# Gated cross attention with an MX-quantised feed-forward: weights rounded by TensorE instead of GpSimd, pairs as the innermost layout step, and a new order of all queues

## The chip, the cores and the metric

The kernel runs on the 8 cores of one Trainium2 chip, each core on its own two batch entries; nothing is exchanged between cores. The metric is the device time of the slowest core in microseconds (us). Each core has a tensor engine (PE, with its weight loads as PEld), a vector engine (DVE), a scalar engine (ACT), GpSimd (POOL) and a queue that starts transfers (SP).

## The reference

For each of 16 batch entries, `x` and `ctx` are 128 rows by 256 columns.

1. `x` is layer-normalised over its 256 columns. `phi` (64 x 128) and `g` project the normalised x, `theta` projects ctx. Scores are 256 x 256, softmax over the last axis, and the result weights `g`. That gives `t_x` (64 x 256), which is normalised with one mean and one variance over all its elements, scaled by gamma and beta, passed through relu and projected by `out_w` (128 x 64). `ctx` is added, the sum is multiplied by `tanh(g_xattn)` and added to x.
2. The new x is layer-normalised again and goes through a gated feed-forward: `gate` and `up` (1024 x 256 weights), `silu(gate) * up`, then `down` (256 x 1024). Activations and weights of all three products are quantised to MX blocks of 32 elements: the block's largest absolute value gives a power of two, each element is rounded to a tiny float relative to it (one fractional mantissa bit for weights, three for activations), and clipped.

```python
amax = max(|x| in the block of 32);  scale = 2 ** (floor(log2(amax)) - 2)
q = round_to_tiny_float(x / scale), clipped to +-6 (weights) or +-7.5 (activations)
out = q_act(silu(q_act(x) @ q_w(gate).T) * (q_act(x) @ q_w(up).T)) @ q_w(down).T
```

## The kernel before, in words

All sizes fit on the chip at once: rows of x and ctx lie in the 128 partitions, two entries side by side (`xin`, `cin`). The 786,432 weights are six groups of 128 x 1024 float32 values (`wraw`), groups 0 to 3 for gate and up, groups 4 and 5 for down. The order of every engine's instructions is written out by hand at the end of that engine's block, and semaphores tie the engines together; an engine works strictly down its list.

**Weights.** Each group goes through this chain. ACT takes scaled absolute values (`weight_abs`, L282). DVE takes the block maxima (`weight_max`, L421: a reduction of 1024 values to 32, whose inner step is 8 elements, since the 8 blocks lie interleaved), masks the exponent (`weight_power`, L427), scales it (`weight_base`, L433) and takes `wm`, the larger of absolute value and base (`weight_m`, L439). GpSimd then rounds with two passes over the group: `weight_shift` (L224, wt = wm - wraw, in float32) and `weight_round` (L230, wround = wm - wt, in bf16, where the loss of low bits does the rounding). DVE clips with two passes (`weight_min` L446 and `weight_max_bound` L452) against bounds that ACT wrote (`weight_bounds`, L287 and L288). PE transposes eight 128 x 128 pieces (L727) and ACT copies them out of PSUM (`weights_out`, L319 and L323).

**Attention.** DVE and GpSimd normalise x (GpSimd does the power of -0.5 in `inverse_root`, L216), PE projects phi, theta and g, scores follow, DVE takes row maxima (L471), ACT exponentials with their sums, DVE the reciprocals (L475), ACT multiplies the probabilities by them (`normalise`, L308), PE transposes the result with the float32 identity (L705), ACT copies (L313), and PE forms t_x (L711). Statistics go through a product with a matrix of averages (L716). `latent_norm` (L493, L495) ends in `hlat`, and L741 adds the projected result to the accumulated x and ctx (L736, L737).

**Feed-forward.** DVE takes the statistics of the new x (L499 to L512), ACT applies them and writes `raw_x` in interleaved block order (`apply_x2`, L350), DVE quantises (L517 to L532), PE transposes tokens and forms gate and up (L759) for two halves of 512 by two entries, k = 0 to 3. ACT takes silu (L338), DVE multiplies (L567), takes maxima two k at a time (L517), GpSimd divides (`inner_divide`, L234), DVE clips and rescales (L529, L532), PE transposes (L782) and multiplies by the down weights (L793). The last of these four transposes is copied by DVE (`last_inner_out`, L562), the others by ACT. DVE adds to x2 (L670) and SP stores.

**Transfers.** SP issues x in two parts, the attention's parameters, weight group 0, ctx, groups 1 to 5, and gamma with beta.

**Idle products.** `idle_products` (L678) multiplies a zero matrix by itself and stores into a bank that nobody reads; 35 of them stand at eight places of PE's list.

Of the kernel before, what the change touches and what calls it, by code (L numbers as in the profile page):

```python
# [7 lines left out]
NCORES = 8  # L8
P = 128
B = 2  # L10
T = 256
# [13 lines left out]

# [10 lines left out]

ROUND_BASE = 2.0 ** 22
BASE_MARGIN = 1 + 2.0 ** -7

WARM_UP = (10, 2, 1, 5, 6, 1, 8, 2)

PARTS = ((0, 1), (2, 3))

def gated_cross_attention_mx_ffn(nc, xc, cc, par, ln, wts, y):
    stack = ExitStack()
    with stack:
# [7 lines left out]
        xin, cin = sb("xin", [P, B, T]), sb("cin", [P, B, T])  # L64
        param = sb("param", [P, N_PARAM])
# [8 lines left out]
        ident, ident16, avg = sb("ident", [P, P]), sb("ident16", [P, P], BF16), sb("avg", [P, P])  # L74
# [9 lines left out]
        nmax, rsum, rinv = sb("nmax", [P, B, HT]), sb("rsum", [P, B, HT]), sb("rinv", [P, B, HT])  # L84
        prob, probT = sb("prob", [P, B, HT, T]), sb("probT", [P, B, HT, T])
# [4 lines left out]
        gctx, x2 = sb("gctx", [P, B, T]), sb("x2", [P, B, T])  # L90
# [5 lines left out]
        wamax, wpow = sb("wamax", [P, GROUPS, GB]), sb("wpow", [P, GROUPS, GB])  # L96
        wbase, wbound = sb("wbase", [P, GROUPS, GB], BF16), sb("wbound", [P, 2, GROUPS, GB], BF16)
        wabs, wm = sb("wabs", [P, GROUPS, GE], BF16), sb("wm", [P, GROUPS, GE], BF16)
        wt, wround = sb("wt", [P, GROUPS, GE]), sb("wround", [P, GROUPS, GE], BF16)
        wclip, wq = sb("wclip", [P, GROUPS, GE], BF16), sb("wq", [P, GROUPS, GE], BF16)  # L100
# [7 lines left out]
        amax_x, pow_x, recip_x = sb("amax_x", [P, B, NX]), sb("pow_x", [P, B, NX]), sb("recip_x", [P, B, NX])  # L108
        amax_i, pow_i, recip_i = sb("amax_i", [P, HALVES, NI]), sb("pow_i", [P, HALVES, NI]), sb("recip_i", [P, HALVES, NI])
        scale_x, scale_i = sb("scale_x", [P, B, NX], BF16), sb("scale_i", [P, HALVES, NI], BF16)  # L110
# [5 lines left out]

# [12 lines left out]
        ps_xT = [transposed(0, HT), transposed(6, HT)]  # L131
        ps_g, ps_mom, ps_tx = ps[:, 1, 0:T], ps[:, 1, 0:2], ps[:, 1, T:2 * T]
        ps_sc = ps[:, 2:4, :].rearrange("p b (t s) -> p b t s", t=HT)
        ps_pT = ps[:, 4:6, :].rearrange("p b (h t) -> p b h t", h=HT)
        ps_wT = [transposed(bank, 2 * UNITS) for bank in (7, 1, 7, 1, 7, 1)]
        ps_gate, ps_up = [ps[:, 2 + n, :] for n in range(2)], [ps[:, 4 + n, :] for n in range(2)]
        ps_iT = [transposed(bank, HC) for bank in (6, 4, 2, 3)]
        ps_dn = [ps[:, bank, 0:T] for bank in (0, 7)]

        x_in = [sem(f"x_in{b}") for b in range(B)]
        c_in, param_in, ln_in = sem("c_in"), sem("param_in"), sem("ln_in")
# [8 lines left out]
        score_mm, max_ok, exp_ok, rinv_ok, norm_ok = sem("score_mm"), sem("max_ok"), sem("exp_ok"), sem("rinv_ok"), sem("norm_ok")  # L151
# [4 lines left out]
        gctx_ok, out_gated_ok, x2_ok = sem("gctx_ok"), sem("out_gated_ok"), sem("x2_ok")  # L156
# [3 lines left out]
        w_abs, w_amax, w_pow, w_base, w_m = sem("w_abs"), sem("w_amax"), sem("w_pow"), sem("w_base"), sem("w_m")  # L160
        w_t, w_round, w_bound, w_clip, w_q = sem("w_t"), sem("w_round"), sem("w_bound"), sem("w_clip"), sem("w_q")
        wT_mm, wT_ok = sem("wT_mm"), sem("wT_ok")
# [7 lines left out]
        iqT_mm, iqT_ok, iqT_last_ok, down_mm, y_ok = sem("iqT_mm"), sem("iqT_ok"), sem("iqT_last_ok"), sem("down_mm"), sem("y_ok")  # L170
# [3 lines left out]
        def spread(scale, units):  # L174

            return scale.rearrange("p (u n) -> p u n", n=NB).unsqueeze(2).broadcast_to([P, units, MXB, NB])

        def elements(t):

            return t.rearrange("p (u w n) -> p u w n", w=MXB, n=NB)  # L180

        def blocks(t):

            return t.rearrange("p (u w n) -> p u n w", w=MXB, n=NB)
# [3 lines left out]
        @block.sync  # L188
        def _(sp):
            for b in range(B):  # L190
                sp.dma_start(xin[:, b, :], xc[:, b, :]).then_inc(x_in[b], 16)
            sp.dma_start(param[:], par).then_inc(param_in, 16)
            sp.dma_start(wraw[:, 0, :], wts[0]).then_inc(w_in[0], 16)
            sp.dma_start(cin[:], cc).then_inc(c_in, 16)
            for g in range(1, GROUPS):
                sp.dma_start(wraw[:, g, :], wts[g]).then_inc(w_in[g], 16)
            sp.dma_start(lnp[:], ln).then_inc(ln_in, 16)
            for t in range(B):
                sp.wait_ge(y_ok, t + 1)
                sp.dma_start(y[:, t, :], x2[:, t, :]).then_inc(y_out, 16)  # L200
            sp.wait_ge(y_out, 16 * B)

        @block.gpsimd
        def _(pool):
            g_ = nc.gpsimd
            g_.memset(neg_half[:], -0.5).then_inc(const_ok, 1)
            g_.memset(ident[:], 0.0).then_inc(zeroed, 1)
            g_.memset(ident16[:], 0.0).then_inc(zeroed, 1)
            pool.wait_ge(zeroed, 2)
            for m in (ident, ident16):  # L210
                g_.affine_select(out=m[:], in_=m[:], compare_op=ALU.not_equal, fill=1.0, base=0,
                                 pattern=[[-1, P]], channel_multiplier=1).then_inc(ident_ok, 1)
# [4 lines left out]

            first, second, whole = slice(0, 1), slice(1, 2), slice(0, 2)

            def weight_shift(g, halves):  # L220

                pool.wait_ge(w_m, g + 1)
                at = slice(halves.start * GE // 2, halves.stop * GE // 2)
                g_.tensor_tensor(wt[:, g, at], wm[:, g, at], wraw[:, g, at],  # L224
                                 ALU.subtract).then_inc(w_t, halves.stop - halves.start)

            def weight_round(g):

                pool.wait_ge(w_t, 2 * g + 2)
                g_.tensor_tensor(wround[:, g, :], wm[:, g, :], wt[:, g, :], ALU.subtract).then_inc(w_round, 1)  # L230

            def inner_divide(k):
                pool.wait_ge(i_recip, next(n for n, ks in enumerate(PARTS) if k in ks) + 1)
                g_.tensor_tensor(elements(q8_i[:, k, :]), elements(raw_i[:, k, :]), spread(recip_i[:, k, :], HI // T),  # L234
                                 ALU.mult, saturate=False).then_inc(i_q8, 1)
# [8 lines left out]

            pool.wait_ge(ln1_ve, 1)
            inverse_root(rstd1[:], ve1[:], B).then_inc(ln1_rstd, 1)

            pool.wait_ge(c_in, 16)
            pool.wait_ge(tanh_ok, 1)  # L250
            g_.tensor_scalar(gctx[:], cin[:], bias_out, tanh_g[:, 0:1], ALU.add, ALU.mult).then_inc(gctx_ok, 1)
            weight_shift(0, whole)
            weight_round(0)
            weight_shift(1, whole)
            weight_round(1)
            weight_shift(2, whole)
            latent_root()
            weight_round(2)
            weight_shift(3, first)
            x2_root()  # L260
            weight_shift(3, second)
            weight_round(3)
            weight_shift(4, whole)
            weight_round(4)
            weight_shift(5, whole)
            weight_round(5)
            for k in range(HALVES):
                inner_divide(k)
# [586 lines left out]
```

## Time and profile before

| what | value |
|---|---|
| time, three runs | 76.12, 76.53, 77.36 us, median 76.53 |
| profiled execution, slowest core (7) | 74.2 us from first to last instruction; its own device time is not given, so the median minus this span, 2.3 us, stands for what lies around it |
| other cores' spans | 72.3 to 74.2 us |
| busy: DVE, PE, POOL, ACT | 59.4, 43.7, 36.6, 31.2 us |
| bytes moved | 4.39 MB, nearly all in the first 18 us |
| mean granted PE clock by die | 0.712 and 0.720 of full speed |

In a timeline a merged line may stand for several instructions; "x8" is their number and the second column the time from the first's start to the last's end.

### The profile page before, as it was taken

To read this page: it belongs to the slowest core of one execution; us is meant where nothing else is said; L and a number is where in the kernel's file an instruction comes from. 1 tells how busy PE (TensorE), PEld (TensorE's weight loads), DVE (VectorE), ACT (ScalarE), POOL (GpSimd) and SP (SyncE) were. 2 spreads that over 40 slices of the span, in tenths; PEclk is the share of its full clock that TensorE was granted. 3 is DMA by queue.
4 is the path that set the end of the run, shared out by engine and by line. 5 is a ranking of instruction groups with operands and counts; after the bars stand their busy time and mean duration, and the time that the engine had idled before them with its cause. 6 is when DMAs were issued, how large, how long until landed. Compare 5 with 4: busy or idle time off the path is not lost.

```text
span 74.2 us, 658 instructions; the slowest of 8 cores (72.3 to 74.2 us)
## 1 busy us (share of the span) xinstructions
PE 43.7 (59%) x189; PEld 23.1 (31%) x189; DVE 59.4 (80%) x90; ACT 31.2 (42%) x67; POOL 36.6 (49%) x30
## 2 busy tenths in 40 slices
PE   3995069940579997004999025189763923069950
PEld 1322018630355184002622022123430502056720
DVE  3243299999999999799899999993699999993150
ACT  6003279566599499100239001454473600526000
POOL 5030043992994900893199997009930586900000
PEclk9999955555555589995556975555599999755589
DMA  0979989981000000000000000000000000000004
GB/s 10 185 188 214 329 245 329 318 328 63 0 0 0 0 0 4 0 0 4 0 0 9 0 0 0 0 0 0 0 0 0 0 0 0 0 0 0 0 0 141
DMA packets 1875, 4.39 MB, mean 59 GB/s; under 512 B 208, under 2 KB 848, under 8 KB 1872
## 3 DMA queue, kind: packets, MB, share of 16 engines
q1 hardware_dynamic: 1872, 4.36, 20.8%
q8 instruction: 1, 0.02, 0.1%
q14 instruction: 2, 0.02, 0.1%
HBM read 4.10 MB, written 0.26 MB: 59 GB/s over the span
## 4 chain that ended last, share of the span: by engine, by line
DVE 55%; PE 14%; issue 11%; DMA 9%; ACT 4%; SPq 2%; POOL 1%; DVEq 0%
DVE wamax L421 13%; DMA wraw<-weights_dram 9%; DVE wclip L446 9%; DVE amax_i L517 5%; PE ps L759 5%; DVE wq L452 4%; PE ps L793 3%; DVE lnb L493 3%; DVE wbase L433 3%; DVE wm L439 3%; PE ps L782 3%; DVE qclip_i L529 2%; PE ps L741 2%; DVE hlat L495 2%; DVE pow_x L520 1%
## 5 line engine op out<-in xcount | busy, mean ns | idle before, releaser
L224 POOL TENSOR_TENSOR wt<-wm,wraw 128x1024 f32<-128x1024 bf16 (+1 forms) x7 | 14.1, 2008 | 8.4 <-DVE wm L439 8.4
L678 PE MATMUL ps<-warm 128*128 128x512 bf16 x35 | 13.9, 547 | 1.3 <-DVE warm L413 1.2
L421 DVE TENSOR_REDUCE wamax<-wraw 128x32 f32<-128x1024 f32 x6 | 12.0, 1998 | 2.8 <-DMA wraw<-weights_dram 2.8
L230 POOL TENSOR_TENSOR wround<-wm,wt 128x1024 bf16<-128x1024 bf16 x6 | 13.1, 2191 | 0.4
L727 PE MATMUL ps<-ident,wq 128*128 128x128 bf16 x48 | 5.0, 265 | 7.0 <-DVE wq L452 7.0
L234 POOL TENSOR_TENSOR q_i<-raw_i,recip_i 128x512 fp8e4<-128x512 f32 x4 | 5.6, 1416 | 4.9 <-DVE recip_i L523 4.9
L452 DVE TENSOR_TENSOR wq<-wclip,wbound 128x1024 bf16<-128x1024 bf16 x6 | 7.8, 1292 | 0.1
L319 ACT ACTIVATE wT_gu<-ps 128x1024 bf16<-128x1024 bf16 x4 | 4.1, 1016 | 7.8 <-PE ps L727 7.8
L282 ACT ACTIVATE wabs<-wraw 128x1024 bf16<-128x1024 f32 x6 | 6.2, 1048 | 2.7 <-DMA wraw<-weights_dram 2.7
L446 DVE TENSOR_TENSOR wclip<-wround,wbound 128x1024 bf16<-128x1024 bf16 x6 | 7.3, 1210 | 0.0
L727 PEld LDWEIGHTS ps<-ident,wq 128*128 128x128 bf16 x48 | 3.9, 122 | 9.7 <-DVE wq L452 9.1
L216 POOL TENSOR_TENSOR rstd<-ve,neg_half 128x2 f32<-128x2 f32 (+1 forms) x3 | 2.1, 713 | 9.6 <-DVE ve L487 4.1
L678 PEld LDWEIGHTS ps<-warm 128*128 128x128 bf16 x35 | 4.1, 129 | 7.7 <-issue 4.8
L759 PE MATMUL ps<-wT_gu,xqT 128*128 128x512 bf16 x16 | 5.5, 503 | 1.5 <-ACT wT_gu L319 1.1
L705 PE MATMUL ps<-ident,prob 128*128 128x128 f32 x8 | 2.2, 431 | 4.1 <-ACT prob L308 4.1
L741 PE MATMUL ps<-hlat,out_gated 64*128 64x256 f32 x4 | 1.2, 704 | 5.2 <-DVE hlat L495 5.2
L567 DVE TENSOR_TENSOR raw_i<-silu,ps 128x512 f32<-128x512 f32 x4 | 2.7, 684 | 1.9 <-PE ps L759 1.9
L439 DVE TENSOR_TENSOR wm<-wabs,wbase 128x1024 bf16<-128x1024 bf16 x6 | 4.1, 684 | 0.1
L517 DVE TENSOR_REDUCE amax_i<-raw_i 128x32 f32<-128x1024 f32 x2 | 4.0, 2003 | 0.0
L782 PE MATMUL ps<-ident,quant_i 128*128 128x128 bf16 x16 | 2.3, 311 | 2.5 <-DVE quant_i L532 2.5
L529 DVE TENSOR_SCALAR qclip_i<-q_i 128x512 bf16<-128x512 fp8e4 x4 | 3.7, 951 | 0.0
L793 PE MATMUL ps<-wT_down,iqT 128*128 128x256 bf16 x16 | 3.5, 391 | 0.0
(90 smaller groups left out, 76.9 us busy)
## 6 DMA issues: line engine op xcount, KB each, us to landing
wraw<-weights_dram SPq DMA_DIRECT2D x6, 512.0 KB, 9.7
xin<-x_dram SPq DMA_DIRECT2D x2, 128.0 KB, 2.3
cin<-ctx_dram SPq DMA_DIRECT2D x1, 256.0 KB, 6.9
lnp<-ln_dram SPq DMA_DIRECT2D x1, 256.0 KB, 11.7
y_dram<-x SPq DMA_DIRECT2D x2, 128.0 KB, 1.8
param<-param_dram SPq DMA_DIRECT2D x1, 163.0 KB, 3.9
```

The costliest lines, as they stand in the source:

```text
L224: g_.tensor_tensor(wt[:, g, at], wm[:, g, at], wraw[:, g, at], ALU.subtract).then_inc(w_t, halves.stop - halves.start)
L230: g_.tensor_tensor(wround[:, g, :], wm[:, g, :], wt[:, g, :], ALU.subtract).then_inc(w_round, 1)
L282: s.activation(wabs[:, g, :], wraw[:, g, :], ACT.Abs, scale=ROUND_BASE).then_inc(w_abs, 1)
L421: v.tensor_reduce(wamax[:, g, :], blocks(wraw[:, g, :]), AX.X, ALU.max, apply_absolute_value=True).then_inc(w_amax, 1)
L439: v.tensor_tensor(elements(wm[:, g, :]), elements(wabs[:, g, :]), spread(wbase[:, g, :], UNITS), ALU.max).then_inc(w_m, 1)
L446: v.tensor_tensor(elements(wclip[:, g, :]), elements(wround[:, g, :]), spread(wbound[:, 0, g, :], UNITS), ALU.min).then_inc(w_clip, 1)
L452: v.tensor_tensor(elements(wq[:, g, :]), elements(wclip[:, g, :]), spread(wbound[:, 1, g, :], UNITS), ALU.max).then_inc(w_q, 1)
L517: return v.tensor_reduce(amax, blocks(raw), AX.X, ALU.max, apply_absolute_value=True)
L678: t_.matmul(ps[:, bank, :], warm[:, 0:P], warm[:], start=True, stop=True)
L727: last = t_.transpose(ps_wT[g][:, (r * HT + h) * 2 + c, :], wq[:, g, at:at + P], ident16[:])
L759: last = t_.matmul(dst[t], xqT[:, t, h, :], wT_gu[:, m, h, n * HC:(n + 1) * HC, :], start=(h == 0), stop=(h == HT - 1))
L793: last = t_.matmul(ps_dn[t], iqT[:, k, c, :], wT_down[:, n * HC + c, :, :], start=(n == 0 and c == 0), stop=(n == NH - 1 and c == HC - 1))
```

## The change

Rounding of weights leaves GpSimd. `weight_abs` now scales by 4, `weight_base` is gone and its place in `weight_m` is taken by the upper bound, which DVE now writes (`weight_bound`); ACT writes only the lower one (`weight_minus`). Then PE adds three products into one bank for each half of a group, and ACT copies the sum to bf16:

```python
def weight_round(g, h):                     # TensorE, 12 times
    pe.wait_ge(w_m, g + 1)
    if g >= 1:
        pe.wait_ge(w_out, 2 * (g - 1) + h + 1)
    t_.matmul(ps_wr[h], ident[:], wraw[:, g, at], start=True, stop=False)       # float32
    t_.matmul(ps_wr[h], step_up[:], wm[:, g, at], start=False, stop=False)      # bf16, +2**20
    t_.matmul(ps_wr[h], step_down[:], wm[:, g, at], start=False, stop=True)     # bf16, -2**20
def weight_out(g, h):                       # ScalarE, 12 times
    act.wait_ge(w_mm, 2 * g + h + 1)
    s.activation(wround[:, g, h * HI:(h + 1) * HI], ps_wr[h], ACT.Copy)
```

The other parts:

- Layout: a block's 32 elements lie as 16 pairs instead of 32 single elements at a step of 8. Reductions read the pairs (`AX.XY`), scales are written twice (`paired`), and `apply_x2` writes pairs. The host prepares the weights in that order.
- `inner_divide` moves from GpSimd to DVE, four times. `last_inner_out` is gone; ACT copies the fourth transpose (`inner_out(3)`).
- `normalise` is gone. GpSimd multiplies the identity by the reciprocals and PE uses that as the moving operand of a real float32 product where it transposed before:

```python
def inverse_sums(b):                        # GpSimd
    pool.wait_ge(rinv_ok, b + 1)
    for t in range(HT):
        last = g_.tensor_scalar(inv_sum[:, b, t, :], ident[:], rinv[:, b, t:t + 1], None, ALU.mult)
    last.then_inc(inv_ok, 1)
```

- GpSimd also adds x and the gated ctx (`x_gctx`), so that `residual` has one float32 product for each entry and not two.
- Transfers: both parts of x in one; parameters and ctx in one (`row`), second in the queue ahead of all weights.
- Theta is projected before phi; both are copied whole. ACT's list starts `theta_out, weight_abs(0), phi_out`.
- PE has 10 idle products: 8 and 1 at the start, and 1 after the attention. In its list the roundings stand between the other steps:

```python
project_theta(); project_phi(); project_g(); scores()
weight_round(0, 0); weight_round(0, 1)
prob_transpose(0); prob_transpose(1); attend(0); attend(1)
idle_products(1, 7)
weight_round(1, 0); moments(); weight_round(1, 1)
weight_transpose(0); residual(); project_out()
weight_round(2, 0); weight_round(2, 1); weight_round(3, 0)
weight_transpose(1); weight_round(3, 1); tokens_transpose()
weight_round(4, 0); gate_up(0); gate_up(1); weight_round(4, 1)
weight_transpose(2); weight_round(5, 0); weight_transpose(3); weight_round(5, 1)
gate_up(2); gate_up(3); weight_transpose(4); inner_transpose(0)
weight_transpose(5); down(0); inner_transpose(1); down(1)
inner_transpose(2); inner_transpose(3); down(2); down(3)
```

- DVE's list is new too. After the block maxima of group 0 it does both row maxima before the maxima of group 1; `inner_max(0)` to `inner_divide(1)` come directly after `inner(1)`; the end runs `inner_divide(2), inner_divide(3), inner_clip(2), inner_rescale(2), inner_clip(3), inner_rescale(3)`.

## Rows read from the trace of the kernel before

**Rows 1.** The page, part 1: busy time, share of the span, instructions of each engine.

```profile
PE 43.7 (59%) x189; PEld 23.1 (31%) x189; DVE 59.4 (80%) x90; ACT 31.2 (42%) x67; POOL 36.6 (49%) x30
```

**Rows 2.** The page, part 4: the chain that ended last, by engine.

```profile
DVE 55%; PE 14%; issue 11%; DMA 9%; ACT 4%; SPq 2%; POOL 1%; DVEq 0%
```

**Rows 3.** Timeline of DVE: start us, duration us, line, operation, [idle before].

```profile
8.88 2.01 DVE L421 TENSOR_REDUCE wamax<-wraw 128x32 f32<-128x1024 f32 x1 [2.75 <-DMA wraw<-weights_dram]
...
14.98 1.69 DVE L433 TENSOR_SCALAR wbase<-wpow 128x32 bf16<-128x32 f32 x1
...
23.93 2.51 DVE L452 TENSOR_TENSOR wq<-wclip,wbound 128x1024 bf16<-128x1024 bf16 x1
...
30.79 2.28 DVE L493 SCALAR_TENSOR_TENSOR lnb<-lna,rstd,lnp 128x256 f32<-128x256 f32 x1 [0.42 <-POOL rstd L216]
33.10 1.14 DVE L495 TENSOR_SCALAR hlat<-lnb 128x256 f32<-128x256 f32 x1
...
38.82 2.64 DVE L446 TENSOR_TENSOR wclip<-wround,wbound 128x1024 bf16<-128x1024 bf16 x1
41.50 2.50 DVE L452 TENSOR_TENSOR wq<-wclip,wbound 128x1024 bf16<-128x1024 bf16 x1
...
53.12 1.88 DVE L446 TENSOR_TENSOR wclip<-wround,wbound 128x1024 bf16<-128x1024 bf16 x1
...
62.38 2.89 DVE L529 TENSOR_SCALAR qclip_i<-q_i 128x512 bf16<-128x512 fp8e4 x2
```

**Rows 4.** Timeline of POOL beside them.

```profile
30.65 2.13 POOL L230 TENSOR_TENSOR wround<-wm,wt 128x1024 bf16<-128x1024 bf16 x1
...
61.91 3.08 POOL L234 TENSOR_TENSOR q_i<-raw_i,recip_i 128x512 fp8e4<-128x512 f32 x2 [1.04 <-DVE recip_i L523]
```

**Rows 5.** Groups by shape: count | busy us, mean ns of one | idle before.

```profile
L678 PE MATMUL ps<-warm 128*128 128x512 bf16 x35 | 13.9, 547 | 1.3 <-DVE warm L413 1.2
...
L421 DVE TENSOR_REDUCE wamax<-wraw 128x32 f32<-128x1024 f32 x6 | 12.0, 1998 | 2.8 <-DMA wraw<-weights_dram 2.8
...
L439 DVE TENSOR_TENSOR wm<-wabs,wbase 128x1024 bf16<-128x1024 bf16 x6 | 4.1, 684 | 0.1
...
L338 ACT ACTIVATE silu<-ps 128x512 f32<-128x512 f32 x4 | 2.4, 597 | 2.5 <-PE ps L759 2.5
...
L471 DVE TENSOR_REDUCE nmax<-ps 128x2 f32<-128x512 f32 x2 | 1.4, 676 | 0.0
...
L517 DVE TENSOR_REDUCE amax_x<-raw_x 128x16 f32<-128x512 f32 x1 | 1.1, 1064 | 0.0
...
L526 DVE TENSOR_TENSOR q_x<-raw_x,recip_x 128x512 fp8e4<-128x512 f32 x1 | 0.7, 691 | 0.0
```

**Rows 6.** Timeline of PE, matmuls.

```profile
19.25 1.09 PE L705 MATMUL ps<-ident,prob 128*128 128x128 f32 x4 [3.58 <-ACT prob L308]
...
27.24 0.59 PE L736 MATMUL ps<-xin,ident 128*128 128x256 f32 x2
27.68 0.59 PE L737 MATMUL ps<-gctx,ident 128*128 128x256 f32 x2
...
48.84 3.57 PE L759 MATMUL ps<-wT_gu,xqT 128*128 128x512 bf16 x8 [0.35 <-ACT xqT L334]
...
69.48 0.63 PE L782 MATMUL ps<-ident,quant_i 128*128 128x128 bf16 x4
```

**Rows 7.** Windows of 1 us: busy of PE, PEld, DVE, ACT, POOL; PEclk, DMA share, GB/s.

```profile
9.00:10.00 1.00, 0.46 (x2) 0.30 (x4) 1.00 (x1) 1.00 (x2) 0.41 (x1) 0.77 1.09 223
...
26.00:27.00 1.00, 0.86 (x10) 0.87 (x11) 1.00 (x3) 1.00 (x2) 0.00 (x0) 0.70 0.00 0
```

**Rows 8.** The page, part 6: issue, KB, us from issue to landing.

```profile
cin<-ctx_dram SPq DMA_DIRECT2D x1, 256.0 KB, 6.9
```

**Rows 9.** Timeline of DVE, its last rescale and the sums behind it.

```profile
67.11 0.43 DVE L532 TENSOR_TENSOR quant_i<-qclip_i,scale_i 128x512 bf16<-128x512 bf16 x1
...
71.09 0.90 DVE L670 SCALAR_TENSOR_TENSOR x<-ps,tanh_g,x 128x256 f32<-128x256 f32 x2 [0.51 <-PE ps L793]
```

More of the change, by code:

```diff
@@ L23 @@
 EXPONENT = 0x7F800000
+WK = 2
+WH = MXB // WK
+NK = NB * WK
 UNITS = 4
@@ L189, in _ @@
         def _(sp):
[L190 to L195, printed above, removed]
+            sp.dma_start(xin[:], xc).then_inc(x_in, 16)
+            sp.dma_start(row[:], row_in).then_inc(param_in, 16)
+            for g in range(GROUPS):
                 sp.dma_start(wraw[:, g, :], wts[g]).then_inc(w_in[g], 16)
@@ L303, in exps @@
                 last.then_inc(exp_ok, 1)
-            def normalise(b):
-                act.wait_ge(rinv_ok, b + 1)
-                for t in range(HT):
-                    last = s.activation(prob[:, b, t, :], prob[:, b, t, :], ACT.Copy, scale=rinv[:, b, t:t + 1])
-                last.then_inc(norm_ok, 1)
             def probT_out(b):
@@ L699, in _, with project_phi, project_theta @@
-            last.then_inc(g_mm, 1)
-            pe.wait_ge(ident_ok, 2)
-            for b in range(B):
-                pe.wait_ge(norm_ok, b + 1)
+            def project_phi():
+                pe.wait_ge(param_in, 16)
+                for b in range(B):
+                    pe.wait_ge(xn1_ok, b + 1)
+                    last = t_.matmul(ps_phi[half[b], :], phiT, xn1[:, b, :], start=True, stop=True)
+                last.then_inc(phi_mm, 1)
+            def project_theta():
+                pe.wait_ge(param_in, 16)
+                for b in range(B):
+                    last = t_.matmul(ps_theta[half[b], :], thetaT, cin[:, b, :], start=True, stop=True)
+                last.then_inc(theta_mm, 1)
@@ new lines, in scores, with project_g @@
+            def scores():
+                pe.wait_ge(thph_ok, 2)
+                for b in range(B):
+                    for t in range(HT):
+                        last = t_.matmul(ps_sc[:, b, t, :], thph[half[b], 0, t * P:(t + 1) * P], thph[half[b], 1, :],
+                                         start=True, stop=True)
+                    last.then_inc(score_mm, 1)
+            def project_g():
+                pe.wait_ge(param_in, 16)
+                pe.wait_ge(xn1_ok, B)
+                for b in range(B):
+                    for h in range(HT):
+                        n = b * HT + h
+                        last = t_.matmul(ps_g[:, n * L:(n + 1) * L], xn1[:, b, h * P:(h + 1) * P], gT, start=True, stop=True)
+                last.then_inc(g_mm, 1)
@@ L756, in project, with residual, project_out @@
-            def project(k, m, dst, done):
+            def residual():
+                pe.wait_ge(x_gctx_ok, 1)
+                pe.wait_ge(thph_ok, 2)
+                for b in range(B):
+                    t_.matmul(ps_out[b], ident[:], x_gctx[:, b, :], start=True, stop=False)
+            def project_out():
+                pe.wait_ge(out_gated_ok, 1)
+                pe.wait_ge(hlat_ok, 1)
+                for b in range(B):
+                    t_.matmul(ps_out[b], out_gated[half[b], :], hlat[half[b], :], start=False, stop=True).then_inc(out_mm, 1)
```

525 lines of the change are left out of this document (262 added, 263 removed).

## The prediction

> **What bounds the kernel now.** I read the busy shares first. DVE is busy for 59.4 us of the 74.2 us span, PE for 43.7, of which 13.9 are idle products, POOL for 36.6 and ACT for 31.2 [rows 1, 5]. The chain that ended last is DVE for 55% of the span and POOL for only 1% [rows 2]. One would conclude that GpSimd costs nothing. The timeline of DVE says otherwise, and it is the view to look at longest. A bf16 pass over a weight group takes 0.68 us on average in `weight_m` [rows 5], yet the same size of pass takes 2.51, 2.64, 2.50 and 1.88 us at 23.93, 38.82, 41.50 and 53.12, and short operations are stretched too [rows 3]. Beside them POOL stands in a long two-input operation: L493 starts at 30.79 and ends at 33.07, POOL's rounding runs from 30.65 to 32.78; two clips take 2.89 us from 62.38 on while POOL divides from 61.91 to 64.99 [rows 4]. DVE is listed as busy while it is held up, so GpSimd's cost sits inside DVE's busy time.
>
> So the path is DVE, from the landing of the first weights (8.88) to its last rescale (67.11 + 0.43 = 67.54), and then a tail of 6.66 us to the end of the span [rows 3, 9].
>
> **The change, part by part.** All sums are made against the span of 74.2 us; the runs' median of 76.53 is 2.3 us above it, and I keep that 2.3.
>
> 1. *GpSimd's rounding and division go.* In the nine stretched rows I subtract a clean length: 0.68 for the four weight passes; 0.43 for each of two clips, from the rescale of the same shape [rows 9]; for the three others no clean row is among mine, so between 0 and 0.69 (the 512-wide float32 pass [rows 5] is longer than any of them), and I take 0.2, 0.5 and 0.4 by their widths of 32 and 256. That gives back 1.5 (14.98), 1.8 (23.93), 1.8 (30.79), 0.7 (33.10), 2.0 (38.82), 1.8 (41.50), 1.2 (53.12) and 2.0 (62.38), together 12.8 us. GpSimd keeps only small work; its new pieces lie beside the scores and the softmax, and if it lost its cover it would hold DVE for less than 1 us. The least is 12.8 minus 1.5 if the short ones are longer than I assume.
>
> 2. *Reductions read pairs.* Six reductions of 1024 take 2.00 us and one of 512 takes 1.06; the 512 values that are read contiguously (from PSUM, row maxima) take 0.68 [rows 5]. From 1.06 and 2.00 the stepped value costs 1.83 ns; a contiguous one costs at most 0.68/512 = 1.3 ns. Nothing in the trace is read as pairs. The bounds for 1024 are 1.2 (if pairs are as good as contiguous, fixed part 0.13 and about 1.07 ns a value) and 2.00 (no effect). I take 1.2: the two-input passes read runs of 8 and show no penalty for a step between runs (0.69 for 512 float32), so the pair, not the long run, is the open point. Eight reductions (six of weights, two of inner values, the same shape) then give back 6.4, the one of x 0.4: 6.8 us, with 0 as the other end. A loss I exclude, since no value is read twice.
>
>    The Trainium skill, page "SBUF — State Buffer", section "Specifications (TRN2)", gives a reason: SBUF has 16-byte lines and wants at least two hits for each line. Our old step was 32 bytes, one hit a line; a pair makes two. By that rule the 6.8 us come in full. Against it stands "VectorE: DVE Perf Modes", in its tier table: a reduction has only the one-element mode whatever its operands. With its cycle table (58 plus the elements, at 0.96 GHz) a 1024 reduction would be 1.13 us by estimate; the measured 2.00 departs from that, so something beside the mode is at work here.
>
> 3. *Division moves to DVE.* Four passes of 0.69 (L526 has the shape [rows 5]): +2.8 us. It lies on the path. The fourth copy leaves DVE's tail for ACT and is costed in step 7.
>
> 4. *Rounding on PE.* One float32 product of 256 columns takes 0.44 us (27.24 to 27.68), one of 512 thus 0.88; a bf16 product of 512 columns took 3.57/8 = 0.45 at half clock, so 0.22 at full [rows 6]. A half group costs 0.88 + 2 x 0.22 = 1.3 us at full clock and 2.6 at half, twelve of them 16 or 31. PE loses most of its 35 idle products (13.9 us). With 29.8 us of real work before, PE has about 46 us to do in mostly full clock: it fits beside DVE, but not freely, since its list is in order. Between the scores and the transposes of probabilities two roundings are put (2.6 to 5.1 us). Before, PE stood idle there for 3.58 us [rows 6], waiting for softmax; this is the cover. The eight transposes of probabilities become real float32 products, which run as two passes each: 1.09 us for four becomes at most 2.2, two times, against the ACT pass `normalise` (4 executions of about half a us) that goes. I cost this at zero, net, between -1.5 and +2.
>
> 5. *Evictions on ACT.* Twelve of 0.6 (the 128x512 silu [rows 5]) are +7.2 us on an engine with 31.2 busy; `normalise` and half the bounds go. About 37 of 59 us: cover enough, the cost is order. `weight_out(2,0)` stands ahead of `apply_x2`, `phi_out` behind `weight_abs(0)`, which waits for the first weights.
>
> 6. *New waits on DVE.* Walking the lists with these lengths, DVE waits for the first scores (0.5) and the second (0.4), since the maxima of group 1 now come behind; for the power of -0.5 at L512 (0.7), which the maxima of group 5 no longer cover; for the first rounding to be evicted and for the products behind it (1 to 3, by PE's clock). I take 3.0, range 0 to 7.
>    The walk gives these marks: x quantised at 33 to 36 us (before 48), last rescale at 51 to 54.
>    Merged transfers: before, x, parameters, group 0 and ctx landed in this order, and ctx 6.9 us after its issue [rows 8]. Now 256 KB of ctx go ahead of group 0: theta starts some 2 us earlier, and the first weights land between 0 and 0.8 us later (ctx landed within 0.7 of them). I take +0.5, on the path; x lands whole, hidden in the wait for weights.
>
> 7. *Tail.* The last rescale ends at 67.54 but the fourth transposes start at 69.48, since `down(0)` and `down(1)` stand in front of them [rows 6, 9]. They now stand earlier: -1.9. ACT's copy for DVE's is +0.1. The tail becomes 4.8 us.
>
> Sum: 67.54 - 12.8 - 6.8 + 2.8 + 3.0 + 0.5 = 54.2 for the last rescale, + 4.8 = 59.0 span, + 2.3 = **61.3 us**.
>
> **The rivals.**
>
> *Pairs do nothing* (or half). The stepped price of 1.83 ns is all the trace has. Then the 6.8 us stay in the path; with softmax and PE's waits unchanged the time is 68.1, with half the effect 64.7. Against it: runs of 8 are read freely. Chance 0.13.
>
> *PE's list sets the pace in part.* PE's clock fell to half in the window at 9 us, behind an idle stretch, and came back only in the window at 26 us, behind the dense attention products [rows 7]. The new list is denser after the scores, but it has fewer idle products, and if half clock holds over half of the roundings, 6 x 1.3 = 7.8 us are added, of which DVE's own work hides about a third. Time 61.3 + 5 = 66. Chance 0.19.
>
> *PE becomes the bound: slower than before.* If the granted clock stays at half for nearly everything, PE needs 31 us for roundings and about 38 for the rest (29.8 real, part of it already at half), with 7 before the parameters have landed and 4 behind the last product: span 80, time about 82. It passes 76.5 if less than about a fifth of PE's work is done at full clock. Before, the mean clock was 0.72 with much longer gaps than now, which speaks against it. Chance 0.03.
>
> *The walk is wrong in another place* (a semaphore order that makes one engine wait for a late one): between 64 and 76, chance 0.04.
>
> **How the numbers follow.** The forecast has 0.61, with its own range of 57 to 64.5: no new waits and a sharper tail give 57, waits of 6 give 64.5. The likeliest time is 61.3. To leave out no more than 2 in 10 the range reaches over most of the two milder rivals: 57 to 68. Within 2% of 76.53 is about what a measurement cannot tell from no change. Faster by over 2%: 0.95, within 2%: 0.02, slower by over 2%: 0.03.
>
> **What the profile of the changed kernel would show.** Step 1: weight passes of DVE all at 0.68, and no row over 1 us but reductions. Step 2: L421's successor at 1.2 us; at 2.0 the first rival holds. Step 3: four divisions of 0.69. Step 4: float32 products of 512 columns about 0.44 apart for each of their two passes at full clock; PEclk at 0.5 beyond 20 us would speak for the second rival, and DVE idle on evictions of the rounding would too. Step 6: x quantised at 33 to 36 us, the last rescale near 54. Step 7: 4.8 us behind it. The forecast is wrong if DVE's busy time falls to about 44 us while its idle time grows by over 6 between the first weights and the last rescale.

## The result, and the profile after

The changed kernel takes 56.75 us (median of 4 runs, 56.61 to 57.25) where the kernel before took 76.65 in the same series; the ratio is 0.751, with a 95% interval of 0.742 to 0.759. Some executions fall into a slower state, in which most often one die of four cores lags at a lower clock; ratios and their intervals leave these out, medians do not. The sum had said 61.3 us, and the median lies 0.25 us below the low end of the range (57); by the ratio, 0.751 of 76.53 is 57.5 us, just inside it. The slowest core's span fell from 74.2 to 54.7 us, the time around it from 2.3 to about 2.

The page of the changed kernel, parts 1 and 4: busy us of each engine with its share of the span, then the chain that ended last by engine.

```profile
PE 45.5 (83%) x216; PEld 23.5 (43%) x216; DVE 40.3 (74%) x92; ACT 34.4 (63%) x68; POOL 8.4 (15%) x22
...
PE 51%; DVE 19%; issue 11%; DMA 11%; POOL 1%; POOLq 1%; SPq 1%; DVEq 0%
```

Against [rows 1] and [rows 2]: DVE has two instructions more and 19 us less busy time. POOL has fallen to 8.4 us. PE is now the larger share of the chain, 51% where it was 14%.

The window from the first block maximum to the last rescale, before and after: length, busy us of PE, PEld, DVE, ACT, POOL, granted clock, DMA share, GB/s.

```profile
8.88:67.54 58.66, 34.48 (x153) 18.57 (x154) 55.44 (x76) 28.70 (x63) 34.84 (x20) 0.68 0.14 43
```

```profile
9.14:49.62 40.48, 37.17 (x189) 20.26 (x187) 36.84 (x79) 30.93 (x63) 4.43 (x7) 0.97 0.18 60
```

The window shrank by 18.18 us, of which DVE's busy time gave 18.60; its idle time went from 3.22 to 3.64 us. So nearly the whole gain is time in which DVE had been counted as busy.

The groups that answer to [rows 5], by shape: count, busy us, mean ns, idle before.

```profile
L401 DVE TENSOR_REDUCE wamax<-wraw 128x32 f32<-128x1024 f32 x6 | 7.2, 1209 | 2.5 <-DMA wraw<-weights_dram 2.5
L265 ACT ACTIVATE wround<-ps 128x512 bf16<-128x512 f32 x12 | 6.9, 598 | 0.9 <-PE ps L714 0.9
...
L421 DVE TENSOR_TENSOR wclip<-wround,wbound 128x1024 bf16<-128x1024 bf16 x6 | 4.0, 685 | 0.1
L427 DVE TENSOR_TENSOR wq<-wclip,wbound 128x1024 bf16<-128x1024 bf16 x6 | 4.0, 684 | 0.0
...
L497 DVE TENSOR_TENSOR q_i<-raw_i,recip_i 128x512 fp8e4<-128x512 f32 x4 | 2.6, 686 | 0.0
...
L487 DVE TENSOR_REDUCE amax_x<-raw_x 128x16 f32<-128x512 f32 x1 | 0.7, 678 | 0.0
```

Every weight pass is at 0.68 us, a reduction of 1024 at 1.21, the one of x at 0.68, a division at 0.69. These are the marks set for steps 1, 2 and 3 (on two other cores one row misses the first of them, see the end).

The timeline of DVE at the marks of steps 6 and 7, to hold against [rows 9]: x quantised, the last rescale, the two sums behind it.

```profile
32.38 0.42 DVE L503 TENSOR_TENSOR quant_x<-qclip_x,scale_x 128x512 bf16<-128x512 bf16 x1
...
49.19 0.43 DVE L503 TENSOR_TENSOR quant_i<-qclip_i,scale_i 128x512 bf16<-128x512 bf16 x1
51.25 0.48 DVE L644 SCALAR_TENSOR_TENSOR x<-ps,tanh_g,x 128x256 f32<-128x256 f32 x1 [1.63 <-PE ps L780]
52.10 0.48 DVE L644 SCALAR_TENSOR_TENSOR x<-ps,tanh_g,x 128x256 f32<-128x256 f32 x1 [0.37 <-PE ps L780]
```

x is quantised at 32.8 us (foretold 33 to 36), the last rescale ends at 49.6 (foretold 54.2) and the tail is 5.1 us (foretold 4.8).

### The profile page after: what moved, and what is told of

The parts are those of the page before. It is cut to its first block, busy times and chain, and to the rows that moved or that the text cites. A ratio compares the mean times of both kernels' runs of the same rounds, so it can differ in the third digit from the quotient of the medians.

```text
span 54.7 us, 722 instructions; the slowest of 8 cores (51.3 to 54.7 us)
## 1 busy us (share of the span) xinstructions
PE 45.5 (83%) x216; PEld 23.5 (43%) x216; DVE 40.3 (74%) x92; ACT 34.4 (63%) x68; POOL 8.4 (15%) x22
## 4 chain that ended last, share of the span: by engine, by line
PE 51%; DVE 19%; issue 11%; DMA 11%; POOL 1%; POOLq 1%; SPq 1%; DVEq 0%
PE ps L712 14%; DMA row<-row_dram 11%; PE ps L751 5%; PE ps L671 4%; PE ps L698 3%; PE ps L681 3%; PE ps L780 3%; PE ps L690 3%; PE ps L714 3%; PE ps L713 3%; DVE quant_i L503 2%; DVE wq L427 2%; DVE q_i L497 2%; DVE amax_i L487 2%; PE ps L664 2%
## 5 line engine op out<-in xcount | busy, mean ns | idle before, releaser
L712 PE MATMUL ps<-wraw,ident 128*128 128x512 f32 x24 | 14.2, 674 | 0.0
L401 DVE TENSOR_REDUCE wamax<-wraw 128x32 f32<-128x1024 f32 x6 | 7.2, 1209 | 2.5 <-DMA wraw<-weights_dram 2.5
L265 ACT ACTIVATE wround<-ps 128x512 bf16<-128x512 f32 x12 | 6.9, 598 | 0.9 <-PE ps L714 0.9
L652 PE MATMUL ps<-warm 128*128 128x512 bf16 x10 | 4.4, 607 | 1.2 <-DVE warm L393 1.2
L712 PEld LDWEIGHTS ps<-wraw,ident 128*128 128x128 f32 x24 | 4.5, 212 | 1.9 <-issue 1.3
L713 PE MATMUL ps<-wm,step_up 128*128 128x512 bf16 x12 | 4.8, 400 | 0.0
L714 PE MATMUL ps<-wm,step_down 128*128 128x512 bf16 x12 | 4.8, 400 | 0.0
L417 DVE TENSOR_TENSOR wm<-wabs,wbound 128x1024 bf16<-128x1024 bf16 x6 | 4.0, 686 | 0.1
L421 DVE TENSOR_TENSOR wclip<-wround,wbound 128x1024 bf16<-128x1024 bf16 x6 | 4.0, 685 | 0.1
L427 DVE TENSOR_TENSOR wq<-wclip,wbound 128x1024 bf16<-128x1024 bf16 x6 | 4.0, 684 | 0.0
## 6 DMA issues: line engine op xcount, KB each, us to landing
wraw<-weights_dram SPq DMA_DIRECT2D x6, 512.0 KB, 10.8
```

Source lines behind the costliest of these rows:

```text
L265: s.activation(wround[:, g, h * HI:(h + 1) * HI], ps_wr[h], ACT.Copy).then_inc(w_out, 1)
L401: v.tensor_reduce(wamax[:, g, :].rearrange("p (u n) -> p u n", n=NB), blocks(wraw[:, g, :]), AX.XY, ALU.max, apply_absolute_value=True).th ...
L427: v.tensor_tensor(elements(wq[:, g, :]), elements(wclip[:, g, :]), spread(wbound[:, 1, g, :], UNITS), ALU.max).then_inc(w_q, 1)
L652: t_.matmul(ps[:, bank, :], warm[:, 0:P], warm[:], start=True, stop=True)
L712: t_.matmul(ps_wr[h], ident[:], wraw[:, g, at], start=True, stop=False)
L713: t_.matmul(ps_wr[h], step_up[:], wm[:, g, at], start=False, stop=False)
```

## The experiments

Three series were run; in each, the kernel before ran beside them at 76.6 to 76.8 us. Theory A of most texts: DVE's busy time held GpSimd's cost, and DVE sets the pace.

**Pairs undone.** Only the layout step, in the changed kernel.

```diff
-WK = 2
+WK = 1
```

> The changed kernel with the pair step undone alone: the 32 elements of a block lie again as single values at a step of 8 (WK = 1), all else as changed. If the pairs are what makes the reductions short, the 1024 reduction goes from 1.21 us back to 2.0 and the 512 one of x from 0.68 to 1.06. Eight and one of them add 6.7 us of DVE work. Theory A (DVE sets the pace nearly everywhere): the time grows by 5.5 to 7, to about 62.5 to 63.8 us. Theory B (PE's list sets the pace up to about 23 us and again from 33 to 42, as the chain of the changed kernel says): reductions beside PE's work cost nothing, those behind it do (one of x, two of inner values, part of group 5): the time grows by 2.5 to 4.5, to 59.3 to 61.3 us. Rival C: reductions are short for another reason than pairs; no change.

Measured: 62.9 us, ratio to before 0.821 (0.812 to 0.831), 6.1 us above the changed kernel. Its groups by shape show what came back:

```profile
L401 DVE TENSOR_REDUCE wamax<-wraw 128x32 f32<-128x1024 f32 x6 | 12.0, 2000 | 0.8 <-DMA wraw<-weights_dram 0.8
L487 DVE TENSOR_REDUCE amax_i<-raw_i 128x32 f32<-128x1024 f32 x2 | 4.0, 1997 | 0.0
L314 ACT ACTIVATE raw_x<-ps,shift,rstd 128x256 f32<-128x256 f32 x2 | 1.4, 794 | 0.1
...
L487 DVE TENSOR_REDUCE amax_x<-raw_x 128x16 f32<-128x512 f32 x1 | 1.1, 1081 | 0.2 <-ACT raw_x L314 0.2
```

The reductions are at 2.00 and 1.08 us again, the lengths of before (2.00 and 1.06). Nothing changed but the order of elements and, with it, the width of the small scale operations (32 values for 64), so the pair makes the reductions short, and rival C is out. The time follows DVE's work nearly fully (6.1 of 6.7 us), as theory A says; theory B, by which PE hides the early ones, had at most 4.5. ACT's write into the stepped order (L314) loses 0.23 us each as well (794 against 564 ns with pairs).

**The kernel before, without GpSimd's rounding.** It leaves the rounding out; all else has the order of before.

```diff
-            weight_shift(0, whole)
-            weight_round(0)
...
-                dve.wait_ge(w_round, g + 1)
+                dve.wait_ge(w_m, g + 1)
...
```

> The kernel before with GpSimd's two rounding passes of every weight group left out, so the weights are not rounded (the clip reads wm directly); DVE, PE and ACT keep every instruction and their order, GpSimd keeps its small work and the four divisions. Theory A (DVE is held while GpSimd runs long passes): the held weight passes fall from 2.5 to 0.68 us, about 10.8 of the 12.8 us of my sum come back (the 2.0 us beside the divisions stay), and the time falls to 65 to 67 us. Rival B (the long DVE passes have another cause, such as their operands): DVE rows stay at 2.5 us and the time falls by less than 2 us, what waiting for the rounding had cost.

Measured: 64.59 us, ratio 0.841 (0.830 to 0.851), 12.1 us less. DVE's timeline, the same instructions as in [rows 3]:

```profile
22.75 0.69 DVE L439 TENSOR_TENSOR wq<-wclip,wbound 128x1024 bf16<-128x1024 bf16 x1
...
27.80 0.48 DVE L480 SCALAR_TENSOR_TENSOR lnb<-lna,rstd,lnp 128x256 f32<-128x256 f32 x1 [0.42 <-POOL rstd L216]
28.32 0.29 DVE L482 TENSOR_SCALAR hlat<-lnb 128x256 f32<-128x256 f32 x1
...
32.92 0.69 DVE L433 TENSOR_TENSOR wclip<-wm,wbound 128x1024 bf16<-128x1024 bf16 x1
...
50.36 2.89 DVE L516 TENSOR_SCALAR qclip_i<-q_i 128x512 bf16<-128x512 fp8e4 x2
```

2.51 became 0.69, 2.28 became 0.48, 1.14 became 0.29, 2.64 became 0.69. The clips at the end, where GpSimd still divides, stay at 2.89 us. This one kernel shows the effect and its control side by side. It also gained more than foretold (12.1 us where the sum had 10.8), since the holds that had no row in the sum went too: DVE's busy time on the slowest core is 47.1 us where it was 59.4, 12.3 less. Taking GpSimd's passes away is thus worth 12 of the 20 us, with no other part of the change.

**GpSimd kept busy in the changed kernel.**

```diff
             x2_root()
+            pool.wait_ge(load_ok, 2)
+            for n in range(8):
+                g_.tensor_tensor(load_out[:, n, :], load_a[:], load_b[:], ALU.subtract)
```

> The changed kernel with eight extra passes on GpSimd over data that nobody else reads or writes (two inputs of 128x1024, bf16 and float32), placed behind its last root, from about 28.7 us on, some 2.15 us each, 17 us together; nothing waits for them. Theory A (DVE is held by them): DVE's two-input and short passes are stretched to the end of the pass beside them, 1 to 1.8 us for each of the eight, and the time grows by 8 to 13 us, to 65 to 70 us, with DVE's busy time up and its instructions the same. Rival B (no hold): no change, within 0.5 us.

Measured: 73.59 us, ratio 0.961 (0.954 to 0.968), 16.8 us above the changed kernel, 3.6 more than the upper end of theory A. The timeline of POOL and of DVE beside it:

```profile
30.41 18.59 POOL L249 TENSOR_TENSOR load_out<-load_a,load_b 128x1024 bf16<-128x1024 bf16 x8
```

```profile
35.62 0.67 DVE L494 TENSOR_REDUCE amax_x<-raw_x 128x16 f32<-128x512 f32 x1
...
37.76 2.10 DVE L501 TENSOR_SCALAR recip_x<-pow_x 128x32 int32<-128x32 int32 x1
39.90 2.56 DVE L504 TENSOR_TENSOR q_x<-raw_x,recip_x 128x512 fp8e4<-128x512 f32 x1
42.50 2.24 DVE L507 TENSOR_SCALAR qclip_x<-q_x 128x512 bf16<-128x512 fp8e4 x1
44.84 2.17 DVE L510 TENSOR_TENSOR quant_x<-qclip_x,scale_x 128x512 bf16<-128x512 bf16 x1
46.93 2.12 DVE L419 TENSOR_SCALAR wbound<-wpow 128x64 bf16<-128x64 f32 x1
```

Read the starts: 37.76, 39.90, 42.50, 44.84, 46.93, each about the length of one GpSimd pass apart (18.59 / 8 = 2.32 us). In this stretch one DVE instruction gets through for each pass, and a 0.2 us operation is listed as 2.1 us busy. The reduction between them keeps its 0.67 us. So single-input operations are held as two-input ones are, and reductions are not. The loss exceeds what I expected, since short instructions are held for nearly a whole pass: the eight held ones lose 1.2 to 1.9 us each, 14.3 together, and this core, the slowest, has a further 1.5 us from the hold at the start told at the end. 18.6 us of useless GpSimd work cost 16.8.

This is what the Trainium skill, page "SBUF — State Buffer", section "SBUF: two separate sides", describes: Vector and GpSimd share a pair of ports under an exclusive lock, held for a whole instruction. The traces here agree: `quant_x`, 0.42 us when GpSimd is idle, lasts 2.17 beside its passes.

**Divisions back on GpSimd.** Its edit moves the four `inner_divide` calls from DVE's list to the end of GpSimd's, the rest as changed.

> The changed kernel with the four inner divisions back on GpSimd (DVE loses 4 x 0.69 us, GpSimd gains 4 passes of 1.2 to 1.5). They now stand in the last chain: for the second pair DVE has little to do beside them. Theory A: two divisions take 2.5 to 3 us instead of 1.3, and DVE's clips are held beside them, so the time grows by 2 to 4 us, to about 59 to 61 us. Rival B (the transfer of work is a gain, since DVE is relieved): the time falls by 0.5 to 1.5 us.

Measured: 59.23 us (58.61 to 59.67), 2.5 us more by the medians; all six executions lie above all eleven of the changed kernel and its control below (56.61 to 58.03). DVE lost 2.6 us of division, and yet its busy time stays where it was: 40.0 to 40.1 us on six of the eight cores, against 40.2 to 40.3 on five of the changed kernel's. The other cores have a second hold at the start, told at the end.

```profile
38.87 2.49 POOL L245 TENSOR_TENSOR q_i<-raw_i,recip_i 128x512 fp8e4<-128x512 f32 x2 [10.39 <-DVE recip_i L498]
47.59 2.59 POOL L245 TENSOR_TENSOR q_i<-raw_i,recip_i 128x512 fp8e4<-128x512 f32 x2 [6.22 <-DVE recip_i L498]
```

```profile
48.99 1.47 DVE L504 TENSOR_SCALAR qclip_i<-q_i 128x512 bf16<-128x512 fp8e4 x1 [1.15 <-POOL q_i L245]
```

DVE waits 1.15 us for the first division and its clip is then held through the second: 1.47 instead of 0.42. The first pair shows the same (a clip of 1.47 us at 40.17). Theory A holds, and step 3's +2.8 us of work on DVE was a gain against the alternative.

**No idle products.**

```diff
-            idle_products(FIRST_WARM, 2)
             pe.wait_ge(ident_ok, 4)
-            idle_products(1, 7)
...
             attend(1)
-            idle_products(1, 7)
```

> The changed kernel without any of its ten idle products. Theory A (they keep the granted clock up at the start): the clock is at half from about 7 to 9 us on until the dense roundings have lifted it, at about 15 to 18 us; scores, two roundings and projections take 1.3 to 2 times as long, and the time grows by 2 to 4 us. Rival B (the clock is at full from the start anyhow and real work keeps it): no change, within 0.5 us.

Measured: 57.79 us (57.31 to 58.58), 1.0 more; its ratio, 0.753 (0.745 to 0.761), cannot be told from the changed kernel's. The 2 to 4 us of theory A did not come, but rival B was not the reason either. The products' lengths say why. In the changed kernel, cores 1 and 2, the projection of g and the scores:

```profile
9.12 1.97 PE L681 MATMUL ps<-row,xn 128*128 128x64 f32 x8
11.02 2.09 PE L671 MATMUL ps<-thph 64*128 64x256 f32 x8
```

```profile
6.96 1.10 PE L681 MATMUL ps<-row,xn 128*128 128x64 f32 x8
8.88 1.14 PE L671 MATMUL ps<-thph 64*128 64x256 f32 x8 [0.81 <-ACT thph L278]
```

By these lengths core 1 runs them at half clock, core 2 at full. Core 2's merged transfer landed at 5.7 us, just behind the idle products; on core 1 it landed at 7.2, and PE had stood idle for 2.01 us. Six of eight cores run their scores in 2.09 us like core 1 (spans of 53.8 to 54.7 us), two like core 2 (51.3 and 51.6). On four of the six PE stood idle for 2.0 to 2.3 us ahead of theta; on the other two (0 and 5) the transfer was early, and PE waited 0.9 and 0.7 us for the two parts of the normalised x instead. The slowest core sets the time, so nine idle products that end too early are worth little: with none at all, the scores take 2.08 or 2.09 us on every core.

**Transfers as before.** x in two parts, parameters, group 0, then ctx.

> The changed kernel with the transfers as before: x in two parts, the parameters alone, weight group 0, ctx, groups 1 to 5. PE's and ACT's lists keep theta first. Theory A (PE's list is on the path from its first projection on, and ctx behind group 0 lands at about 9.5 us): theta starts 2.3 us later than with the merged transfers (9.5 for 7.2), and the time grows by 1.5 to 2.5 us. Rival B (the first weights set the start of the path): group 0 lands 0.3 us earlier and the time falls by up to 0.3 us.

Measured: 59.71 us, ratio 0.777 (0.768 to 0.786), 3.0 more than the changed kernel. On the slowest core theta starts at 10.43 us instead of 7.21:

```profile
10.43 1.12 PE L671 MATMUL ps<-row 128*64 128x256 f32 x4 [5.77 <-DMA row<-row_dram]
```

That is 3.2 us later where 2.3 were expected, and the loss lies above theory A's upper end of 2.5. All eight cores now run their scores in 2.09 us, the half-clock length, where six did. So ctx ahead of group 0 is a real part of the gain, 3 us that my sum had no term for: I had entered only the later weights (+0.5). The run also puts x back into two parts, and no run has that alone. It keeps theta first; the merging of parameters and ctx, with ctx early, was tested by the next.

**Parameters apart, phi and g first.** Two transfers, ctx still ahead of the weights; ACT copies phi and theta ahead of the first absolute values.

```diff
...
-            project_theta()
             project_phi()
             project_g()
+            project_theta()
```

> A variant of the changed kernel: parameters and ctx in two transfers in the same place of the queue; PE projects phi and g first and theta last, ACT copies phi and theta before the first absolute values. If the path starts with the landing of the merged transfer (7.2 us), parameters alone land at about 5.5 and phi can start with the normalised x at 6.0, so PE's list is about 1 us ahead: the time falls by 0.7 to 1.5 us, to 55.3 to 56. Rival: the landing of the first weights (9.1 us) and the row maxima decide, no change.

Measured: 58.19 us (57.09 to 58.75), ratio 0.751 (0.740 to 0.762), the changed kernel's ratio. The expected gain did not come. PE starts phi at 6.0 to 7.0 us on all cores, but on four of them at half clock, with theta and the scores so on five, and the scores begin at 9.07 to 11.85, no earlier on the slowest. Two transfers and this order in place of one transfer and theta first neither help nor hurt here that this measurement can tell; the two were not tried apart.

**Late idle products.** 4, 3 and 2 in PE's gaps between the down products.

> The changed kernel with nine more idle products in PE's gaps between 45.9 and 48.9 us (4, 3 and 2), into a bank that is free by then. The granted clock falls to half near 47 us in the changed kernel and the last products (down, 8 of 256 columns and 8 transposes) run at half. If the idle products keep it at full, the last two down products take 1.0 instead of 1.9 us, and the time falls by 0.8 to 1.2 us. Rival: the gaps are too short to matter or the idle products delay the transposes: no change, or up to 0.5 us more.

Measured: 57.12 us (56.35 to 57.74), which cannot be told from the changed kernel's 56.75 or its control's 57.39 below (56.61 to 58.03 together). The gain of 0.8 to 1.2 us is not shown. In its trace the end did change: two sets of 4 down products take 0.61 us each, and each has its own wait:

```profile
50.41 0.61 PE L780 MATMUL ps<-wT_down,iqT 128*128 128x256 bf16 x4
51.20 0.61 PE L780 MATMUL ps<-wT_down,iqT 128*128 128x256 bf16 x4 [0.19 <-ACT iqT L306]
```

The changed kernel took 1.89 us for the eight of them in one stretch. The tail from the last rescale to the last sum went from 2.96 (49.62 to 52.58) to 2.27 us (50.06 to 52.33), so filling the gaps shortens this end too, but 0.7 us is less than the spread that the start leaves between the cores (spans of 51.2 to 54.5 us here).

**A control, and a longer start.** The changed kernel again, and the same with

```diff
-FIRST_WARM = 8
+FIRST_WARM = 14
```

> The changed kernel as it is, as the control for its variants of this series on the same chip: 56.3 to 57.5 us. On most cores the first projections run with products of half-clock length from about 8 or 9 us on until about 16 us, on one or two cores, where the first transfers land early, they do not.

> The changed kernel with 14 instead of 8 idle products at the start of PE's list (FIRST_WARM). They end at 6.2 to 7.6 us instead of 5.2, where the merged transfer lands at 5.7 to 7.2. Theory A (the idle stretch of up to 2 us before theta lets the clock fall, and scores and the first two roundings then run at half length, some 2.5 us on the slowest cores): more cores keep the full clock, and the time falls by 1 to 2.5 us, to 54.3 to 55.8. Rival B (the wait for the theta and phi copies at 9 to 10.5 us makes it fall anyway, or chance does): no change within 0.5 us.

Measured: control 57.39 us, ratio 0.748 (0.738 to 0.758), as expected; with 14 idle products 55.95 us (54.88 to 56.22), ratio 0.719 (0.712 to 0.726). The intervals don't meet, and all six executions lie below the eleven of the changed kernel and its control. The gain is 1.4 us by the medians and 2.2 by the ratios. The same core (5) in both, first the control:

```profile
7.14 1.12 PE L664 MATMUL ps<-row 128*64 128x256 f32 x4 [1.95 <-DMA row<-row_dram]
...
9.05 1.97 PE L681 MATMUL ps<-row,xn 128*128 128x64 f32 x8
10.95 2.09 PE L671 MATMUL ps<-thph 64*128 64x256 f32 x8
12.97 2.07 PE L712 MATMUL ps<-wraw,ident 128*128 128x512 f32 x2
```

```profile
6.93 0.65 PE L664 MATMUL ps<-row 128*64 128x256 f32 x4
...
7.95 1.10 PE L681 MATMUL ps<-row,xn 128*128 128x64 f32 x8
10.53 1.14 PE L671 MATMUL ps<-thph 64*128 64x256 f32 x8 [1.47 <-ACT thph L278]
11.60 1.13 PE L712 MATMUL ps<-wraw,ident 128*128 128x512 f32 x2
```

The idle stretch of 1.95 us before theta is filled and everything behind it has the full-clock length. In this profile all eight cores run their projections and scores so, against two in the control, and the spans lie between 52.3 and 53.2 us (control: 51.4 to 54.8). The fastest core gains nothing (52.3 against 51.4), and those behind it catch up.

**Both ends.** 14 idle products, 3 more ahead of the scores, and the nine late ones.

> As the last, with 3 more idle products between the g projection and the scores, and the nine late ones between 45.9 and 48.9 us. If the clock theory holds at both ends, the start saves 1 to 2.5 us and the end 0.8 to 1.2 us: 53.3 to 55 us, the fastest version. If only the end works: 55.8 to 56.5.

Measured: 55.73 us, ratio 0.727 (0.722 to 0.733). By its median it is 0.2 below the last and by its ratio slightly above it, and the 53.3 to 55 us of the full theory did not come, although the mean granted clock of the eight cores went from 0.90 to 1.00 up to 0.985 to 1.00. What stands in it beside the 14 gains nothing that shows.

**Normalisation back on ACT.**

```diff
-            inverse_sums(0)
-            inverse_sums(1)
...
+                    last = s.activation(prob[:, b, t, :], prob[:, b, t, :], ACT.Copy, scale=rinv[:, b, t:t + 1])
...
```

> The changed kernel with the normalisation back on ACT (four passes of about 0.45 us in place) and plain transposes of the probabilities on PE (8 instead of 16 matmul instructions); GpSimd forms no diagonals. PE is the chain from the first transfer to about 23 us in the changed kernel. Theory A (PE's list is what sets the time there): PE saves about 0.9 us at full clock and 2 at half, but ACT's copies of the first rounding and of the transposes come up to 1.8 us later: between -0.5 and +1.5 us. Rival B (the diagonals are a clear gain): +1.5 to +3 us.

Measured: 57.67 us, ratio 0.747 (0.741 to 0.753) against the control's 0.748. That lies in theory A's range, and rival B is out: the diagonals on GpSimd are worth nothing here. PE saves 0.9 us (the eight transposes take 1.04 instead of 1.95 for the sixteen passes) and then waits 0.86 us for ACT's copy.

## Why the prediction came out as it did

The direction, the mechanism and the likeliest case held; the time was 4.6 us too high, and the low end of the range 0.25 too high by the medians. More than half of it is one term, the new waits of step 6. By its own steps:

1. *GpSimd's work goes, -12.8.* Right in place and cause, and too small. The kernel before without the rounding passes lost 12.1 us, with the 2.0 beside the divisions still there. DVE's busy time in the window fell by 18.6 where steps 1 to 3 give 16.8. Of the missing 1.8, some 1.4 are held rows of before that had no place in the sum: 0.8 at 45.02, and 0.15 to 0.2 each at 14.09, 19.87 and 22.05. The rest are small differences in clean lengths, such as 0.29 for L495 where I took 0.4.

```profile
45.02 1.00 DVE L520 TENSOR_SCALAR pow_x<-amax_x 128x16 int32<-128x16 int32 x1
```

   "Less than 1 us" for GpSimd's new pieces was wrong on two of eight cores, where they hold DVE for 1.55 us, as told at the end; the slowest core is not one of them.
2. *Reductions, -6.8.* Right: the nine reductions went from 17.1 to 10.3 us, and undoing it cost 6.1 us of time. Of the two ends, 1.2 was the true one; 1.21 was measured. The rule of 16-byte lines in "SBUF — State Buffer" of the Trainium skill had pointed there, and the one-element mode in "VectorE: DVE Perf Modes" was no obstacle; the 1.13 us estimated from that page's cycle table was 0.08 short, and the measured 1.21 decides.
3. *Divisions, +2.8.* 4 x 0.69, right, and shown to be the better place, by 2.5 us of the medians.
4. *Rounding on PE, at zero.* The lengths were right: a half group takes 1.29 us at full clock (three products from 28.01 to 29.30) and the row of the window gives a mean granted clock of 0.97, though the lengths up to about 16 us are those of half clock. The cover held in the sense that DVE's idle time rose by only 0.4 us, but PE is now 83% busy and half of the chain. The softmax gap of 3.58 us on PE is gone.
5. *Evictions, at zero.* 0.598 us each, ACT 63% busy, no group waited for it for long. Right.
6. *New waits, +3.0.* This is the step that failed. The waits did appear, 2.8 us in all with two of 0.2. But they took the place of waits that the old order had, 0.42 us before L493, 0.17 before L499, 0.85 and 1.02 before L567, 2.5 us together, and I added the new ones without taking off the old. First the two largest of before, then the new ones and what stands in the old ones' place:

```profile
50.81 0.69 DVE L567 TENSOR_TENSOR raw_i<-silu,ps 128x512 f32<-128x512 f32 x1 [0.85 <-PE ps L759]
52.51 0.69 DVE L567 TENSOR_TENSOR raw_i<-silu,ps 128x512 f32<-128x512 f32 x1 [1.02 <-PE ps L759]
```

```profile
13.12 1.29 DVE L445 TENSOR_REDUCE nmax<-ps 128x2 f32<-128x512 f32 x2 [1.51 <-PE ps L671]
28.68 0.16 DVE L484 SCALAR_TENSOR_TENSOR shift<-mv,rstd 128x2 f32<-128x2 f32 x1 [0.81 <-POOL rstd L213]
35.83 1.42 DVE L534 TENSOR_TENSOR raw_i<-silu,ps 128x512 f32<-128x512 f32 x2
```

   DVE's idle time in the window went from 3.22 to 3.64 us, so net the term was +0.4. Of the error of 4.6 us at the last rescale this is 2.6, DVE's busy time (step 1) is 1.8, and the landing of the first weights (0.26 instead of 0.5) the rest. The early ctx had no term either; with the transfers in the old order the same kernel needs 3.0 us more.
7. *Tail, 4.8.* 5.1, with the last down products at half clock.

Of the rivals, pairs without effect fell with the first view of the groups. PE at half clock was real until about 16 us on six of eight cores, and again from about 47 us on; at the start it costs 1.4 us (2.2 by the ratios), not 5, and no chain of it makes the kernel slower than before.

Measured one at a time, GpSimd's rounding passes are worth 12.1 us, the pairs 6.1 and the early ctx 3.0. That is 21.2 against the 19.9 us of the whole; the first was measured in the kernel before and the others in the changed one, so they need not add up.

What stays open: what the new order of DVE's and PE's lists is worth, which no run undoes by itself; how much of the 1.4 us at the start belongs to the idle stretch and how much to the moment at which each core's transfer lands, which differs from run to run; and whether the merging of the two parts of x does anything beside putting ctx early.

## What to carry to other kernels

- An engine that is "busy" may be held. Compare the same shape of instruction across the timeline before believing its share; here a fifth to a quarter of DVE's 59.4 us was GpSimd's (12.1 us for the rounding, 2.0 beside the divisions), and the chain of waits put 1% on GpSimd.
- A sum of new waits needs the old ones subtracted. Count idle time in a window before and after, not waits that appear.
- With eight cores the slowest decides, so fill the idle stretch ahead of a late transfer for the core on which it is longest, and read the clock from the lengths of products.

## What the runs showed that was not expected

- GpSimd and DVE nearly alternate. With GpSimd's passes back to back, DVE gets about one instruction through for each 2.1 to 2.6 us, be it 0.2 us long and with a single input. It is not strict: beside the eight passes two others slipped in at their clean length, `weight_m` at 32.48 (0.68 us) and `weight_power` at 37.65 (0.18). Reductions pass freely (0.67 us).
- The change brought a small hold of its own. With ctx early, GpSimd's `gctx` and `x_gctx` can start together with DVE's normalisation of x, which no core of the kernel before shows (0.73 us for both parts on all eight). On cores 0 and 5 of the changed kernel it takes 2.3 us. Core 0:

```profile
6.10 2.29 DVE L440 TENSOR_SCALAR xn<-xin,mv,rstd 128x256 f32<-128x256 f32 x2 [0.91 <-POOL rstd L213]
```

```profile
6.06 0.76 POOL L235 TENSOR_SCALAR gctx<-row,tanh_g 128x512 f32<-128x512 f32 x1
6.97 1.26 POOL L238 TENSOR_TENSOR x_gctx<-gctx,xin 128x512 f32<-128x512 f32 x1
```

  PE then waits 0.9 and 0.7 us for x, and the scores behind have the half-clock length (2.09 us) although the transfer was early. In the run with the pairs undone the two cores with this hold are the two slowest (61.0 and 60.8 us, the others 58.9 to 60.1). Moving these two operations behind x's normalisation was not tried.
- The row of the granted clock and the lengths of products can disagree. Core 1 of the changed kernel:

```profile
9.00:12.00 3.00, 3.00 (x14) 2.64 (x14) 2.30 (x4) 2.79 (x5) 0.76 (x1) 1.00 0.97 298
12.00:15.00 3.00, 3.00 (x9) 1.10 (x6) 1.88 (x3) 1.15 (x5) 0.00 (x0) 1.00 1.01 358
```

  It says 1.00 (2.4 GHz), while the products in that stretch take 1.97, 2.09 and 2.08 us, the lengths at 1.2 GHz; core 2 has 1.10, 1.14 and 1.12 for the same ones. On core 0 the row says 0.55 and 0.50 for the same stretches, and there the scores and the first rounding's float32 product take 2.09 and 2.07 us, as on core 1, so I go by the lengths. The same holds for the first idle products, nine in 4.02 us, 0.43 each, where 0.22 is the full-clock step.
- The fastest versions measured are the changed kernel with 14 idle products at the start (55.95 us, 0.719 of the time before) and the same with idle products at both ends (55.73 us, 0.727); which of the two is faster is not settled.
